# x stored by partition and routed by halves, maxima tiles 18 units ahead, six score banks in the last groups

## The chip, the cores and the metric

The kernel runs on the 8 cores of one Trainium2 chip. Each core computes 256 of the 2048 output rows, with its own copy of the weights and of the batch entry that its rows belong to; the cores do not talk to each other. The metric is the device time of the slowest core in microseconds, as the median of several runs. The engines of a core are TensorE (PE, its weight loads PEld), VectorE (DVE), ScalarE (ACT), GpSimd (POOL) and SyncE (SP), which here only issues transfers.

## What is computed

A "macaron" block in fp32: half a mixture-of-experts FFN, attention with a distance bias, half an FFN, each behind a layer norm.

```python
def ffn(x):                                    # 16 experts of width 64, the two best of each token
    r = sigmoid(x @ gate_w + gate_b)
    v, idx = top_k(r, k=2); v = v / sum(v)
    all_outputs = einsum('bsei,eid->bsed', silu(x@experts_wg) * (x@experts_wu), experts_wd)
    return x + mlp(x, shared_wg, shared_wu, shared_wd) + sum(v * take_along_axis(all_outputs, idx))
def attn(x):                                   # 16 heads of width 8, T = 1024, not causal
    scores = q @ k.T / sqrt(8) + slopes[h] * minimum(j - i, 0)
    return softmax(scores) @ v @ W_proj + b_proj
x = x + 0.5 * ffn(layernorm(x))                # x: (2, 1024, 128)
x = x + attn(layernorm(x))
x = x + 0.5 * ffn(layernorm(x))
```

## The kernel before

**Stages.** The first FFN runs over all 1024 tokens of the batch entry (the keys need them) in two halves of 512, `ffn1`; the attention over the core's own 256 queries; the last FFN over these 256, `ffn2`. All experts are computed for all tokens, and the weights of the two chosen ones multiply the hidden values. A matrix product is split into three products of fp32r parts, high x high, high x low and low x high (`PARTS2`): ScalarE's `weights_high`, `turned` and `hidden_high` write the rounded part, and VectorE's `turned_low` or GpSimd's `weights_low` and `split_hidden` subtract it.

**Order.** Every engine's program is written out by hand and runs in order; engines wait on semaphores alone. Nothing is scheduled by a tool.

**Prologue.** SP issues the loads one behind the other: x of half 0, the small `early` weights, x of half 1, the expert weights in four pieces (`PIECES`), and the rest. A norm L (`norm1[0]` and `norm1[1]` for the halves, `norm2` and `norm3` later) is `moments` on VectorE, `inverse_deviation` on GpSimd, `normalise` (on VectorE for norm 1 and 3, on ScalarE for norm 2, as x * rstd + shift), `turn` (a transpose on TensorE) and `turned`/`turned_low`. Then come the router: `logits` on TensorE and VectorE, `tanh` on ScalarE, `route` (the top two) on VectorE, `split_weights` on GpSimd (three bf16 parts), `turn_weights` on TensorE, and `weights_out` on ScalarE, which writes `wT`. TensorE fills waits with products whose result is not used: `start_clock`, `keep_clock` and `keep_warm`.

**Loop of the FFN.** `chunks` runs over n = 0 to 17: a half has a shared chunk (c = 0) and eight chunks of two experts. In step n TensorE does `gate_up(n + 2)` (six products), `weights(n + 1)` (one, which spreads the router's weights over the rows), `beside(n)` and `down(n - 2)` (three products). ScalarE does `silu_of(n + 1)` and `hidden_high(n)`, VectorE `gated_of` and `hidden_of`, GpSimd `split_hidden`.

**Attention.** There are LAST = 8 groups G (4 groups of 4 heads, first for the keys around the queries, then for the rest), each of UNITS = 8 units u; k is the unit within a group. Per unit TensorE does one `scores` (512 columns in a PSUM bank) and some `tile`s: products of all queries with 512 keys that only serve to find the row's maximum. VectorE reduces each tile. When the eight tiles of group G + 1 are done, GpSimd's `split_maxima` writes the maxima as two parts beside q, TensorE's `turn_maxima(G + 1)` transposes them, ScalarE's `maxima` copies them and GpSimd's `heads_less_top` writes the queries from which the scores then come out with the maximum already taken off. ScalarE's `exp` follows each score, and `pv(w)` takes two units with the values; after a group ScalarE's `sums` copies the sums out and `turn_sums` transposes them.

Tile b may run ahead of unit u up to this line, and a score must wait for the exp that last used its bank:

```python
ahead = min(u + LEAD + 1, 11 + 5 * u // 4, LAST * SLABS_TILES)
return bank[(2, 3)[u % 2]] if u < THIRD else bank[(5, 2, 3)[(u - THIRD) % 3]]
```

## Time and profile before

| | |
|---|---|
| median of 3 runs | 166.2 us (166.17 to 167.04) |
| profiled execution | 166.18 us, of which the span from first to last instruction 163.7 us |
| spans of the cores | 162.2 to 163.7 us, granted clock 0.985 to 1.000 |
| busy, share of the span | PE 87%, DVE 62%, POOL 56%, ACT 54% |
| stages on core 7 | prologue to 23.4, first FFN to 67.5, attention to 138.7, projection and last FFN to 163.7 us |

The profile is of core 7, the slowest. Times in it are microseconds from the span's first instruction. A line of the timeline has start, length, engine, line of the kernel, operation, what is written and read, how many, and in brackets the idle time of the engine before it and what ended it. Products of TensorE overlap, so a product of 512 columns is shown some 0.4 us long where the next starts 0.23 us later; starts say more than lengths there. A name like `probs` in the prologue stands for memory that is shared: the raw expert weights lie where the probabilities come later.

### The profile page before, as it was taken

How to read it: one execution, taken by the hardware profiler on the slowest of the kernel's cores; microseconds unless marked ns; L12 is line 12 of the kernel's file. 1: busy time of each engine (PE TensorE's matmuls, PEld its weight loads, DVE VectorE, ACT ScalarE, POOL GpSimd, SP SyncE). 2: the span in 40 equal slices, each digit the busy share in tenths (PEclk: the TensorE clock that was granted, in tenths of full speed). 3: DMA queues.
4: the chain of work that ended last, by engine and by line, in shares of the span. 5: the costliest groups of instructions: out<-in, count | busy, mean ns of one | idle time of the engine just before them, and what ended most of it. 6: DMA issues, size and time to landing. Idle time of an engine off the chain costs nothing.

```text
span 163.7 us, 2733 instructions; the slowest of 8 cores (162.2 to 163.7 us)
## 1 busy us (share of the span) xinstructions
PE 142.4 (87%) x851; PEld 93.3 (57%) x851; DVE 101.9 (62%) x290; ACT 89.1 (54%) x187; POOL 91.8 (56%) x151
## 2 busy tenths in 40 slices
PE   3979939999999999997898969798989797888981
PEld 1348626776776767755556546464544343658870
DVE  3473764996558557698956877666868111338871
ACT  3045625355644854684965565656666676404740
POOL 8449297479999559637755658663250500020760
PEclk9999996999999999999999999999999999999999
DMA  3899940000000017432022021000000000000001
GB/s 113 164 283 316 330 112 2 4 0 2 0 2 0 4 19 174 107 88 64 17 52 76 21 60 40 0 0 2 4 0 0 0 2 4 0 0 0 4 0 32
DMA packets 6413, 8.57 MB, mean 52 GB/s; under 512 B 800, under 2 KB 4320, under 8 KB 6272
## 3 DMA queue, kind: packets, MB, share of 16 engines
q1 hardware_dynamic: 6400, 8.41, 19.0%
q8 instruction: 7, 0.11, 0.3%
q14 instruction: 6, 0.05, 0.1%
HBM read 5.92 MB, written 0.13 MB: 37 GB/s over the span
## 4 chain that ended last, share of the span: by engine, by line
PE 64%; DVE 8%; DMA 7%; ACT 5%; issue 5%; POOL 5%; SPq 2%; POOLq 1%; DVEq 0%; ACTq 0%
PE psum L1113 17%; PE psum L1345 10%; PE psum L1169 9%; PE psum L1286 7%; DMA probs<-in_gate_up_dram 7%; PE psum L1325 5%; DVE top L970 3%; PE psum L1153 3%; PE psum L1188 2%; PE psum L1357 2%; PE psum L1298 2%; PE psum L1245 1%; ACT probs L755 1%; PE psum L1220 1%; POOL q_heads L525 1%
## 5 line engine op out<-in xcount | busy, mean ns | idle before, releaser
L755 ACT ACTIVATE probs<-psum 128x512 f32<-128x512 f32 x64 | 35.5, 605 | 17.9 <-PE psum L1325 11.8
L421 POOL TENSOR_TENSOR hidden_low<-hidden,hidden_high 128x512 fp32r<-128x512 f32 (+3 forms) x25 | 28.2, 1132 | 16.5 <-ACT hidden_high L701 16.3
L970 DVE TENSOR_REDUCE top<-psum 128x1 f32<-128x512 f32 x32 | 20.8, 685 | 9.0 <-PE psum L1286 8.9
L1286 PE MATMUL psum<-k_rows,q_heads 128*128 128x512 f32 x64 | 25.7, 414 | 0.0
L977 DVE CUSTOM_DVE_ANT_0 silu<-psum,decay 128x512 f32<-128x512 f32 x32 | 20.4, 686 | 5.8 <-PE psum L1286 5.8
L701 ACT ACTIVATE hidden_high<-hidden 128x512 fp32r<-128x512 f32 (+3 forms) x27 | 15.0, 558 | 13.8 <-DVE hidden L924 13.8
L924 DVE TENSOR_TENSOR hidden<-gated,psum 128x512 f32<-128x512 f32 (+1 forms) x24 | 14.3, 597 | 11.4 <-PE psum L1153 11.0
L1113 PE MATMUL psum<-xT_high,w_gate_up_high 128*128 128x512 f32 (+1 forms) x51 | 20.2, 397 | 0.0
L1325 PE MATMUL psum<-q_heads,k_rows 128*128 128x512 f32 x48 | 19.6, 439 | 0.3 <-ACT probs L755 0.3
L1113 PE MATMUL psum<-xT_high,w_gate_up_low 128*128 128x512 f32 (+1 forms) x51 | 18.9, 370 | 0.0
L1113 PE MATMUL psum<-xT_low,w_gate_up_high 128*128 128x512 f32 (+1 forms) x51 | 18.8, 368 | 0.0
L525 POOL CAST q_heads<-q_turned 32x256 fp32r<-32x256 f32 x36 | 14.3, 398 | 6.5 <-ACT q_turned L748 4.8
L1345 PE MATMUL psum<-probs,v 128*32 128x256 f32 x256 | 16.9, 385 | 0.0
L907 DVE TENSOR_TENSOR gated<-silu,psum 128x512 f32<-128x512 f32 (+1 forms) x24 | 14.1, 592 | 2.6 <-ACT silu L694 1.7
L1286 PEld LDWEIGHTS psum<-k_rows,q_heads 128*128 128x128 f32 x64 | 11.9, 188 | 5.5 <-issue 2.8
L694 ACT ACTIVATE silu<-psum 128x512 f32<-128x512 f32 (+3 forms) x27 | 13.7, 513 | 1.6 <-PE psum L1113 1.6
L1169 PE MATMUL psum<-hidden_high,w_down_high 128*128 128x512 f32 (+3 forms) x27 | 12.3, 456 | 0.0
L1325 PEld LDWEIGHTS psum<-q_heads,k_rows 128*128 128x128 f32 x48 | 8.8, 188 | 6.1 <-ACT probs L755 4.0
L547 POOL CAST q_all<-top 128x8 fp32r<-128x8 f32 x8 | 1.6, 197 | 18.1 <-DVE top L984 11.8
L1113 PEld LDWEIGHTS psum<-xT_high,w_gate_up_high 128*128 128x128 f32 x51 | 10.1, 197 | 2.0 <-issue 0.7
L556 POOL TENSOR_TENSOR probs<-probs,decay_exp 128x512 f32<-128x512 f32 x8 | 10.2, 1286 | 1.7 <-ACT probs L755 1.7
L1193 PE MATMUL psum<-wT 128*128 128x512 bf16 x28 | 8.7, 471 | 2.6 <-DVE wT L1006 2.6
(136 smaller groups left out, 258.8 us busy)
## 6 DMA issues: line engine op xcount, KB each, us to landing
decay_exp<-in_decay_exp_dram SPq DMA_DIRECT2D x1, 1024.0 KB, 13.1
decay<-in_decay_dram SPq DMA_DIRECT2D x4, 256.0 KB, 5.4
raw_rows<-keys_high SPq DMA_DIRECT2D x8, 128.0 KB, 2.6
probs<-in_gate_up_dram SPq DMA_DIRECT2D x1, 640.0 KB, 10.7
x<-in_x_dram SPq DMA_DIRECT2D x2, 256.0 KB, 4.6
probs<-in_down_dram SPq DMA_DIRECT2D x1, 512.0 KB, 8.4
q_all<-in_q_all_dram SPq DMA_DIRECT2D x1, 512.0 KB, 10.0
raw_rows<-keys_low SPq DMA_DIRECT2D x4, 128.0 KB, 2.6
```

What stands on the lines that cost most here:

```text
L421: eng.tensor_tensor(hid_parts[1][n % RING][rows, 0:F.width], hid[n % HID][rows, 0:F.width], hid_parts[0][n % RING][rows, 0:F.width].bitcas ...
L525: pool.tensor_copy(q_heads[rows, g, j], q_turned[rows, g]).then_inc(done, 1)
L701: act.activation(hid_parts[0][n % RING][rows, 0:F.width], hid[n % HID][rows, 0:F.width], ACT.Copy).then_inc(F.high_s, 1)
L755: act.activation(probs[:, w % SLOTS, 2 * pair:2 * pair + 2], score_of(u).rearrange("p (j t) -> p j t", j=2), ACT.Exp).then_inc(exp_s, 1)
L924: dve.tensor_tensor(to, gated[e % 2][:, 0:F.width], weights_of(F, e), ALU.mult).then_inc(F.hid_s, 1)
L970: dve.tensor_reduce(top[:, b:b + 1], tile_of(b), AX_X, ALU.max).then_inc(tile_free_s, 1)
L977: dve.tensor_tensor_reduce(junk[:, b % 2], tile_of(b), table, 1.0, -3.0e38, ALU.add, ALU.max, top[:, b:b + 1]).then_inc(tile_free_s, 1)
L1113: ins = pe.matmul(out, w_gu[a][:, at:at + P], xT[b][:, F.cols[s]], start=(k == 0), stop=(k == 2))
L1169: ins = pe.matmul(out_ps[:, 0:F.width], w_dn[a][rows, at:at + C], hid_parts[b][n % RING][rows, 0:F.width], start=(c == 0 and k == 0), stop ...
L1286: pe.matmul(tile_of(b), q_heads[:, g, j, i * P:(i + 1) * P], k_rows[:, g, at:at + SLAB], start=True, stop=True).then_inc(tile_s, 1)
L1325: ins = pe.matmul(score_of(u), k_rows[:, g, at:at + P], q_heads[:, g, heads].rearrange("p j t -> p (j t)"), start=True, stop=True)
L1345: ins = pe.matmul(acc_ps[j * JW:(j + 1) * JW], v_tiles[:, p * TPS + s, at:at + JW], probs[:, w % SLOTS, j], start=(s == 0), stop=(s == TPS ...
```

## The change

- x and the output lie in DRAM by partition, so that a partition's four or two tiles are one run of bytes. `early` is loaded from ScalarE's queue.
- The expert weights' first part comes in three pieces A, B and C (384, 768 and 1024 columns) in place of two of 896 and 1280; A and B are loaded ahead of x's second half. VectorE subtracts A, B and C, GpSimd the two pieces of the down weights.
- Half 0 alone goes through norm, turning, routing and the splitting of its router weights. Half 1's moments come behind half 0's route on VectorE; ScalarE normalises it (x * rstd + shift); TensorE turns it in step n = 1 of the loop and does its router products in step 3, VectorE its route behind chunk 5 (before: chunk 3).
- var_eps and the negated mean are made on VectorE. Norm 2 of half 0 comes one step earlier in the loop, and keys and queries with it.
- Idle products: 13 at the start, then two behind each of three waits, ahead of the first turn, and three more behind the turning of the router weights.
- LEAD is 18, the ramp 4/3 of a tile per unit. From unit 48 the scores use six banks. VectorE copies the sums of groups 5 to 7; the last four pv come one by one.

The three places below show the order of the instructions. On ScalarE in the prologue, before (L662 rounds weights, L666 the turned x, L676 is the router's tanh, L694 the silu, L681 writes wT, L701 the rounded hidden values):

```order
L662 ACTIVATE w_gate_up_high<-probs 128x896
L666 ACTIVATE xT_high<-psum 128x512 x2
L662 ACTIVATE w_down_high<-probs 64x128
L662 ACTIVATE w_down_high<-probs 128x1024
L662 ACTIVATE w_gate_up_high<-probs 128x1280
L676 ACTIVATE wts<-wts 128x64
L694 ACTIVATE silu<-psum 64x512
L694 ACTIVATE silu<-psum 128x512
L676 ACTIVATE wts<-wts 128x64
L694 ACTIVATE silu<-psum 128x512
L681 ACTIVATE wT<-psum 48x512
L701 ACTIVATE hidden_high<-hidden 64x512
```

The same place after (L673 rounds weights, L677 the turned x, L687 is the tanh, L705 the silu, L692 wT, L682 normalises half 1, L712 the hidden values):

```order
L677 ACTIVATE xT_high<-psum 128x512
L673 ACTIVATE w_gate_up_high<-probs 128x384
L673 ACTIVATE w_gate_up_high<-probs 128x768
L687 ACTIVATE wts<-wts 128x64
L705 ACTIVATE silu<-psum 64x512
L673 ACTIVATE w_down_high<-probs 64x128
L705 ACTIVATE silu<-psum 128x512 x2
L692 ACTIVATE wT<-psum 48x512
L673 ACTIVATE w_down_high<-probs 128x1024
L682 ACTIVATE x_n<-x,minus_mean_rstd,rstd 128x128 x4
L712 ACTIVATE hidden_high<-hidden 64x512
L673 ACTIVATE w_gate_up_high<-probs 128x1024
```

The down weights and the last piece of the expert weights went from ahead of the tanh to behind wT, and half 1's normalisation came in there.

On TensorE from the start to the first product of the experts, before (L1193 idle products, L1088 turns x_n, L1096 and L1098 the router's products):

```order
L1193 MATMUL psum<-wT 128x512 x16
L1088 MATMUL psum<-early,x_n 128x128 x4
L1193 MATMUL psum<-wT 128x512 x5
L1088 MATMUL psum<-early,x_n 128x128 x4
L1193 MATMUL psum<-wT 128x512 x7
```

and after:

```order
L1225 MATMUL psum<-wT 128x512 x19
L1114 MATMUL psum<-early,x_n 128x128 x4
L1225 MATMUL psum<-wT 128x512 x5
L1122 MATMUL psum<-w_route_parts,xT_high 128x32
L1124 MATMUL psum<-w_route_parts,xT_low 128x16
```

Half 1's turn left this place, and 19 idle products stand ahead of the first turn where 16 stood.

On TensorE about unit 48, before (L1286 tiles, L1325 scores, L1298 the turn of group 7's maxima, L1345 pv):

```order
L1286 MATMUL psum<-k_rows,q_heads 128x512
L1325 MATMUL psum<-q_heads,k_rows 128x512 x2
L1286 MATMUL psum<-k_rows,q_heads 128x512
L1325 MATMUL psum<-q_heads,k_rows 128x512 x2
L1298 MATMUL psum<-early,q_all 128x128 x2
L1345 MATMUL psum<-probs,v 32x256 x8
L1325 MATMUL psum<-q_heads,k_rows 128x512 x3
```

and after (L1365 scores, L1335 the turn of group 7's maxima, L1385 pv, L1397 the turn of a group's sums):

```order
L1385 MATMUL psum<-probs,v 32x256 x8
L1365 MATMUL psum<-q_heads,k_rows 128x512 x4
L1335 MATMUL psum<-early,q_all 128x128 x2
L1385 MATMUL psum<-probs,v 32x256 x8
L1365 MATMUL psum<-q_heads,k_rows 128x512 x3
L1397 MATMUL psum<-early,gated 128x128 x2
```

The last tiles left this place: they stand in units up to 45 now, and group 6's scores follow one another.

The diff, cut to its core:

```diff
-GU_FIRST = P + 3 * 2 * P
+GU_FIRST, GU_SECOND = P + 2 * P, P + 4 * 2 * P
...
-LEAD = 14
+LEAD = 18
...
+SIXTH = 6 * UNITS
+ACT_SUMS = 5
...
+    if u >= SIXTH:
+        return bank[(1, 7, 0, 3, 5, 2)[(u - SIXTH) % 6]]
     return bank[(2, 3)[u % 2]] if u < THIRD else bank[(5, 2, 3)[(u - THIRD) % 3]]
...
+PIECES = [piece(raw_gu[:, 0:GU_FIRST], w_gu, 0, GU_FIRST),
+          piece(raw_gu[:, GU_FIRST:GU_SECOND], w_gu, GU_FIRST, GU_SECOND - GU_FIRST),
+          piece(raw_sd, w_dn, NCH * C, C, I), piece(raw_dn, w_dn, 0, NCH * C),
+          piece(raw_gu[:, GU_SECOND:], w_gu, GU_SECOND, GU - GU_SECOND)]
...
+def weights_low(eng, n):
+    raw, high, low = PIECES[n]
+    eng.wait_ge(high_s[n], 1)
+    eng.tensor_tensor(low, raw, high.bitcast(F32), ALU.subtract).then_inc(low_s[n], 1)
...
-        sp.dma_start(early, d["early"]).then_inc(early_s, 16)
+        sp.dma_start(raw_gu[:, 0:GU_FIRST], d["gate_up"][:, 0:GU_FIRST]).then_inc(raw_s[A_], 16)
+        sp.dma_start(raw_gu[:, GU_FIRST:GU_SECOND],
+                     d["gate_up"][:, GU_FIRST:GU_SECOND]).then_inc(raw_s[B_], 16)
...
-        sp.dma_start(raw_gu[:, 0:GU_FIRST], d["gate_up"][:, 0:GU_FIRST]).then_inc(raw_s[0], 16)
...
-        sp.dma_start(raw_gu[:, GU_FIRST:], d["gate_up"][:, GU_FIRST:]).then_inc(raw_s[3], 16)
+        sp.dma_start(raw_gu[:, GU_SECOND:], d["gate_up"][:, GU_SECOND:]).then_inc(raw_s[C_], 16)
...
-            pool.wait_ge(var_s, L.nth + 1)
-            pool.tensor_scalar(var_eps[:, t], mv[:, t, 1], EPS, None, ALU.add).then_inc(eps_s, 1)
...
-        def minus_mean(s):
...
-            pool.tensor_tensor(shift[:, t], mv[:, t, 0], rstd[:, t], ALU.mult).then_inc(shift_link_s, 1)
-            pool.wait_ge(shift_link_s, s + 1)
-            pool.tensor_scalar(shift[:, t], shift[:, t], -1.0, None, ALU.mult).then_inc(shift_s, 1)
...
+        def minus_mean(L):
+            t = slice(L.tiles.start, L.tiles.stop)
+            pool.wait_ge(rstd_s, L.nth + 1)
+            pool.tensor_tensor(shift[:, t], negated[:, t], rstd[:, t], ALU.mult).then_inc(shift_s, 1)
...
-        inverse_deviation(norm1[1])
-        weights_low(0)
-        weights_low(1)
+        pool.wait_ge(xn_s, TPS)
...
-        weights_low(2)
+        inverse_deviation(norm1[1])
+        minus_mean(norm1[1])
+        weights_low(pool, SHARED_)
+        weights_low(pool, DOWN_)
         for n in range(NS * N - 1):
...
-            if n == 15:
+            if n == 14:
...
-            if n == 4:
+            if n == 5:
...
+        def normalise(L, k):
+            act.wait_ge(shift_s, L.nth)
+            for n in L.tiles[k:k + 1]:
...
+        act.dma_start(early, d["early"]).then_inc(early_s, 16)
...
-        weights_high(0)
...
-        turned(norm1[1])
-        for n in range(1, len(PIECES)):
-            weights_high(n)
+        weights_high(A_)
+        weights_high(B_)
...
+        weights_high(SHARED_)
...
-        tanh(ffn1, 1)
...
         weights_out(ffn1, 0)
+        weights_high(DOWN_)
+        for k in range(TPS):
+            normalise(norm1[1], k)
         for n in range(NS * N):
...
-            if n == 6:
+            if n == 1:
+                weights_high(C_)
+            if n == 2:
+                turned(norm1[1])
+            if n == 5:
+                tanh(ffn1, 1)
+            if n == 7:
                 weights_out(ffn1, 1)
...
+            if n == 12:
+                for k in range(TPS):
+                    normalise(norm2[0], k)
             if n == 13:
-                for k in range(TPS):
-                    normalise(0, k)
-            if n == 14:
...
-            if n == 14:
+            if n == 13:
...
-                if k == 4 and G > 0:
+                if k == 4 and 0 < G <= ACT_SUMS:
...
-        sums(LAST - 1)
...
+            t = slice(L.tiles.start, L.tiles.stop)
+            dve.wait_ge(var_s, L.nth + 1)
+            if L in norm2 or L is norm1[1]:
+                dve.tensor_scalar(negated[:, t], mv[:, t, 0], -1.0, None, ALU.mult)
+            dve.tensor_scalar(var_eps[:, t], mv[:, t, 1], EPS, None, ALU.add).then_inc(eps_s, 1)
...
+        dve.memset(wT, 0.0).then_inc(wt_zero_s, 1)
...
-        dve.memset(wT, 0.0).then_inc(wt_zero_s, 1)
-        for L in norm1:
-            moments(L)
-        for L in norm1:
-            normalise(L)
+        moments(norm1[0])
+        normalise(norm1[0])
...
-        turned_low(norm1[1])
+        weights_low(dve, A_)
+        weights_low(dve, B_)
         logits(ffn1, 0)
...
-        logits(ffn1, 1)
-        raw, high, low = PIECES[-1]
-        dve.wait_ge(high_s, len(PIECES))
-        dve.tensor_tensor(low, raw, high.bitcast(F32), ALU.subtract).then_inc(last_low_s, 1)
-        chunk(ffn1, 0)
-        for n in range(NS * N):
-            if n > 0:
-                chunk(ffn1, n)
-            if n == 3:
+        moments(norm1[1])
+        hidden_of(ffn1, 0)
+        for n in range(1, NS * N):
+            chunk(ffn1, n)
+            if n == 2:
+                weights_low(dve, C_)
+                turned_low(norm1[1])
+            if n == 4:
+                logits(ffn1, 1)
+            if n == 5:
...
-            if n in (5, 6):
-                half_normal(ffn1, n - 5)
+            if n in (6, 7):
+                half_normal(ffn1, n - 6)
...
-        for G in range(LAST - 3, LAST):
+        for G in range(ACT_SUMS, LAST):
+            dve.wait_ge(pv_s, (G + 1) * TPS)
+            dve.wait_ge(y_turned_s, G - 1)
+            dve.tensor_copy(y_sb[:, G % 2], acc_ps).then_inc(y_s, 1)
...
+            if F is ffn1 and n == 0:
+                pe.wait_ge(low_s[A_], 1)
             if c == 0:
...
-            if at == GU_FIRST:
-                pe.wait_ge(last_low_s, 1)
+            if F is ffn1 and s == 0 and at == GU_FIRST:
+                pe.wait_ge(low_s[B_], 1)
+            if F is ffn1 and s == 0 and at == GU_SECOND:
+                pe.wait_ge(low_s[C_], 1)
             depth = 2 if F is ffn1 else DEPTH2
...
-            if n < 2:
-                pe.wait_ge(low_s, n + 2)
+            if n == 0:
+                pe.wait_ge(low_s[SHARED_], 1)
+            if n == 1:
+                pe.wait_ge(low_s[DOWN_], 1)
...
-            if n == 14:
+            if n == 13:
...
-            if n == 6:
+            if n == 1:
+                pe.wait_ge(ffn1.wt_s, 1)
+                turn(norm1[1])
+            if n == 3:
+                logits(ffn1, 1)
+            if n == 7:
...
-            if n == 14:
+            if n == 13:
...
-                pe.wait_ge(exp_s, score_before(u) + 1)
+                if SIXTH <= u < SIXTH + 3:
+                    pe.wait_ge(tile_free_s, LAST * SLABS_TILES - 2 + u - SIXTH)
+                else:
+                    pe.wait_ge(exp_s, score_before(u) + 1)
             if s == 0:
...
-        start_clock(16)
+        start_clock(13)
+        pe.wait_ge(x_in_s[0], 16)
+        start_clock(2)
+        pe.wait_ge(stats_s, 1)
+        start_clock(2)
+        pe.wait_ge(rstd_s, 1)
+        start_clock(2)
...
         start_clock(5)
-        turn(norm1[1])
-        start_clock(7)
...
         logits(ffn1, 0)
-        pe.wait_ge(low_s, 1)
         gate_up(ffn1, 0)
-        logits(ffn1, 1)
         gate_up(ffn1, 1)
...
-        pe.wait_ge(ffn1.z_s, NS)
...
+        keep_warm(3)
         chunks(ffn1, before, beside, turn_query)
...
-                ahead = min(u + LEAD + 1, 11 + 5 * u // 4, LAST * SLABS_TILES)
+                ahead = min(u + LEAD + 1, 11 + 4 * u // 3, LAST * SLABS_TILES)
                 for b in range(done, ahead):
...
-                if k % 4 == 3 and u > 3:
+                if k % 4 == 3 and 3 < u < LAST * UNITS - 1:
...
+                if u == LAST * UNITS - 3:
+                    pv(LAST * TPS - 4)
+                if u == LAST * UNITS - 1:
+                    pv(LAST * TPS - 3)
                 if k == 6 and G > 0:
...
-    out = nc.dram_tensor("out_0_dram", (OWN, C), F32, kind="ExternalOutput").ap()
-    tiled = "(n p) c -> p n c"
-    build_program(nc, d, d["x"].rearrange(tiled, p=P), out.rearrange(tiled, p=P))
+    out = nc.dram_tensor("out_0_dram", (P, NI * C), F32, kind="ExternalOutput").ap()
+    tiled = "p (n c) -> p n c"
...
-    own = {"x": x[core // SHARING][order_of(core)], **positions(core), **shared}
+    own = {"x": by_partition(x[core // SHARING][order_of(core)]), **positions(core), **shared}
```

## Rows read from the trace of the kernel before

**Rows 1.** The page: busy times, the chain by engine, two groups of instructions.

```profile
PE 142.4 (87%) x851; PEld 93.3 (57%) x851; DVE 101.9 (62%) x290; ACT 89.1 (54%) x187; POOL 91.8 (56%) x151
...
PE 64%; DVE 8%; DMA 7%; ACT 5%; issue 5%; POOL 5%; SPq 2%; POOLq 1%; DVEq 0%; ACTq 0%
...
L701 ACT ACTIVATE hidden_high<-hidden 128x512 fp32r<-128x512 f32 (+3 forms) x27 | 15.0, 558 | 13.8 <-DVE hidden L924 13.8
```

**Rows 2.** Chain that ended last, in order of time: start, length, what.

```profile
15.80 1.27 ACT w_gate_up_high L662
```

**Rows 3.** Timeline of all engines, 2 to 23 us.

```profile
2.58 5.75 PE L1193 MATMUL psum<-wT 128*128 128x512 bf16 x16 [2.58 <-DVE wT L1006]
...
5.87 1.04 POOL L489 TENSOR_TENSOR rstd<-var_eps,half_power 128x4 f32<-128x4 f32 x1
...
6.83 1.01 PEld L1193 LDWEIGHTS psum<-wT 128*128 128x128 bf16 x5 [0.28 <-issue]
...
8.80 1.09 DVE L865 TENSOR_SCALAR x_n<-x,mean_var,rstd 128x128 f32<-128x128 f32 x4
...
9.27 1.01 PE L1088 MATMUL psum<-early,x_n 128*128 128x128 f32 x4 [0.93 <-DVE x_n L865]
...
10.49 0.95 ACT L662 ACTIVATE w_gate_up_high<-probs 128x896 fp32r<-128x896 f32 x1 [5.70 <-DMA probs<-in_gate_up_dram]
...
13.03 0.37 PE L1096 MATMUL psum<-w_route_parts,xT_high 128*128 128x32 f32 x1
...
16.98 0.24 ACT L676 ACTIVATE wts<-wts 128x64 f32<-128x64 f32 x1
...
19.55 1.48 DVE L1020 TENSOR_TENSOR w_gate_up_low<-probs,w_gate_up_high 128x1280 fp32r<-128x1280 f32 x1
19.57 1.61 POOL L410 TENSOR_TENSOR sigmoid<-wts,inv 128x64 f32<-128x64 f32 x1
...
22.36 0.38 PE L1107 MATMUL psum<-identity_bf,wts_parts 128*48 128x128 bf16 x4 [2.29 <-POOL wts_parts L415]
```

**Rows 4.** Stretches: length, busy time of each engine (instructions), granted clock, DMA share, GB/s.

```profile
23.42:31.92 8.50, 8.50 (x29) 5.70 (x30) 5.58 (x23) 3.93 (x7) 6.14 (x5) 0.80 0.01 3
31.92:34.25 2.33, 2.33 (x12) 1.72 (x10) 1.94 (x4) 1.12 (x2) 0.49 (x1) 1.00 0.00 0
...
109.61:117.14 7.53, 6.92 (x56) 3.90 (x53) 5.37 (x10) 4.90 (x11) 2.45 (x8) 1.00 0.01 3
...
124.69:138.74 14.05, 11.74 (x108) 5.80 (x104) 3.44 (x12) 9.38 (x21) 2.77 (x9) 1.00 0.01 2
```

**Rows 5.** Waits of TensorE: us in total, times, longest.

```profile
PE psum L1298 <- POOL q_all L549: 5.2, 6, 1.3
```

**Rows 6.** GpSimd's second instruction of `split_weights`: ns min/median/max, starts.

```profile
L410 POOL TENSOR_TENSOR sigmoid<-wts,inv x2: 288/948/1609, 19.6 to 35.7; 128x64 f32<-128x64 f32 x2
```

**Rows 7.** Timeline of the first FFN, 48 to 56 us.

```profile
48.53 2.53 POOL L421 TENSOR_TENSOR hidden_low<-hidden,hidden_high 128x512 fp32r<-128x512 f32 x2
...
49.47 0.87 DVE L853 BATCH_NORM_STATS2 stats<-x 128x6 f32<-128x128 f32 x4
...
53.22 1.65 ACT L671 ACTIVATE x_n<-x,minus_mean_rstd,rstd 128x128 f32<-128x128 f32 x4
...
55.72 0.60 PE L1088 MATMUL psum<-early,x_n 128*128 128x128 f32 x4
```

**Rows 8.** Timeline of the attention, from unit 18 to the last pv.

```profile
96.43 0.41 PE L1298 MATMUL psum<-early,q_all 128*128 128x128 f32 x2 [1.26 <-POOL q_all L549]
...
104.43 0.41 PE L1298 MATMUL psum<-early,q_all 128*128 128x128 f32 x2 [1.15 <-POOL q_all L549]
...
130.24 1.59 ACT L755 ACTIVATE probs<-psum 128x512 f32<-128x512 f32 x3
...
136.81 1.93 PE L1345 MATMUL psum<-probs,v 128*32 128x256 f32 x32
```

47 lines of the change are left out of this document (22 added, 25 removed).

## The prediction

> **What bounds the kernel now.** I read the page first. TensorE is busy 87% of the span and carries 64% of the chain that ended last; no other engine carries over 8% [rows 1]. So the time is TensorE's work plus what it waits for, and the three stages have to be read apart. In the *prologue* the chain runs through the last quarter of the expert weights: ScalarE copies it at 15.80 [rows 2], and only behind it in ScalarE's queue stands the router's tanh (16.98). From there go VectorE's top two, GpSimd's split of the router weights and TensorE's turning of them at 22.36, after an idle time of 2.29 us [rows 3]. In the *first FFN* the loop is TensorE's own: a chunk of ten products takes 2.33 us, 0.233 each [rows 4]. In the *attention* TensorE waits six times, 5.2 us in all, for GpSimd to split the column maxima of the next group of heads [rows 5], because the maxima tiles are issued 14 units ahead and VectorE has only just reduced the last of a group when TensorE wants to turn it. After the last tile a unit still costs 14.05/16 = 0.88 us [rows 4], with a third of the products gone: three score banks, with pv between, leave ScalarE and TensorE waiting on one another.
>
> **The change, part by part.** The profiled execution took 166.18 us (span 163.7 and 2.5 around it), the median is 166.2; the sum is made on the span.
>
> *Routing of the first half.* Before, x_n of half 0 starts at 8.80, because both halves' moments stand ahead of it on VectorE, although rstd is done at 6.91 [rows 3]. After, it can run from 6.95 to 8.04 even if x lands no earlier; a longer run per partition can only help. But TensorE has 19 idle products ahead of the turn. Before, they went at 0.425 us until 6.83, 4.25 us after the first at 2.58, and five in 1.01 us then [rows 3]. VectorE now zeroes wT first, so the first starts some 1.0 us earlier, at 1.55: ten slow to 5.8, nine at 0.233 to 7.9. The turn stands at 7.9 to 8.5; each of the four added waits is over by then. ScalarE's copy and VectorE's low part take 0.6 to 0.7 each, the router's products start at 10.0 (before 13.03 [rows 3]) and end at 11.1. ScalarE meanwhile rounds A and B, at 1.27 us for 1280 columns [rows 2] some 0.5 and 0.8 us, VectorE splits them (1.48 us for 1280 [rows 3], so 0.5 and 0.9) by 11.5. ScalarE needs B at 9.7. Ahead of it and with it 912 KB have to land, where before 1040 KB had when ScalarE began on its first weights at 10.49 [rows 3]; at that rate B is there at 9.2, so I cost the landing at nothing, and at 1 us if it is not. Router sums 0.5, tanh at 12.05 (before 16.98 [rows 3]), top two 2.0: chosen weights at 14.35.
>
> *GpSimd's split of the router weights* took 2.8 us from its second instruction at 19.57 to the turn at 22.36, and that instruction alone 1.61, while VectorE ran its 1.48 us subtraction of two SBUF tensors beside it [rows 3]; the same instruction for half 1 took 0.288 [rows 6]. After, VectorE runs the moments of half 1 beside it. That this pair does not collide I read from half 0's second norm: GpSimd's two low parts of 512 columns take 2.53 us together, 1.27 each, though VectorE's statistics run beside them from 49.47 to 50.34 [rows 7]. So I take 1.5 us, with the old 2.8 as the far bound, and the turn of the weights stands at 16.05 instead of 22.36: 6.3 us. The Trainium skill (GPSIMD Engine Reference, Key points) says that GpSimd shares its SBUF interfaces with VectorE, and contends with VectorE instructions in a two-port mode or with two SBUF inputs. The slow instruction agrees for two inputs [rows 3]. If the statistics ran in a two-port mode the rule would let the split take up to the old length and the sum would lose 1.3.
>
> *What is late next.* The six idle products and three more now cover the waits, so TensorE should not repeat the stretch at a granted 0.80 [rows 4]; I book nothing for it, since other queues set the pace there. ScalarE has wT at 17.05 and then, in order, the high parts of DOWN (1.0), four normalisations of half 1 (1.65, as for half 0 [rows 7]), hidden 0 (0.6), C (1.0), hidden 1 (0.6), silu 3 (0.6; by the page's mean [rows 1]): 22.5. VectorE splits C until 22.6, then the turned half 1 (0.7), then waits and does gated 3 (0.7): 24.4. The up product of chunk 5 waits for that, hidden 3 is ready at 25.1, then weights (0.23), the router's products of half 1, which TensorE did before while it waited anyway (1.0), and the down product (0.7). Chunk 6 then starts at 27.1 against 31.92 [rows 4]: 4.8 of the 6.3 are left. VectorE has slack after that (1.4 of 2.33 us per chunk), and the route of half 1 (2.0) fits.
>
> *Norm 2 a chunk earlier.* Before, x_n is complete at 54.87 and TensorE wants it at 55.72 [rows 7]; one chunk earlier TensorE wants it at 53.4, and the two GpSimd instructions that are gone return only some 0.6. ScalarE stands waiting for the shift with hidden 12 behind it. I book a stall of 0.8. The keys gain a chunk, but the tiles after them go at VectorE's pace, so nothing comes of it. First FFN: 4.8 - 0.8 = 4.0 us, from 2.5 (slow split) to 5.5 (no stall, x earlier).
>
> *Maxima 18 ahead.* The first of the six waits stays, since up to unit 4 both formulas issue the same tiles. The wait of 1.26 at 96.43 shrinks by one unit (0.9), that of 1.15 at 104.43 goes [rows 8]. The other four waits are 5.2 - 2.4 = 2.8, or 0.7 each; the first stays, the two in groups 4 and 5 go (1.3), the last I count in the tail. That is 3.35 us. What would be late next is TensorE itself: a group of 7.53 [rows 4] less about 0.8 is its 8 scores, 8 tiles, two pv pairs and two turns back to back, and the exps it needs are done by then, if by a narrow margin. Four tiles move into units 10 to 24: four times 0.233, 0.9 us back. Group gain 2.4.
>
> *Six banks, sums on VectorE, pv one by one.* From unit 48 TensorE has about 10 us of work left and ScalarE 16 exps at 1.59/3 = 0.53 [rows 8], 8.5 us, and one copy instead of two per group. With 0.6 to the first exp, 0.65 from the last to the end of its pv (before, two pairs of pv in 1.93 us stood behind the last score [rows 8]), and about 0.8 for the heads of the last group, which GpSimd delivers only after ScalarE's copy, that is 10.9 against 14.05: 3.1. Bounds: 1.0, if the heads hold the scores, to 3.8. VectorE's copies of the sums have nothing ahead of them, for its tiles end at unit 46. Attention: 2.4 + 3.1 = 5.5.
>
> *The rest.* var_eps on VectorE saves a hop in the last norm (0.1), the store in runs twice as long some 0.2: 0.3.
>
> Sum: 4.0 + 5.5 + 0.3 = 9.8 us; a span of 153.9 and a time of 156.4.
>
> **Rivals.** *(1) ScalarE's queue eats the first FFN's gain.* Between wT and silu 3 it now holds 4.7 us of weights and normalisations that stood ahead of the router before. For it: the 1.5 us that I already give back there. Against: chunk 6 would have to start 4 us later than the steps above give. Only attention and the rest remain: 166.2 - 5.8 = 160.4. *(2) The attention groups keep their period.* TensorE is busy 6.92 of 7.53 us of a group [rows 4]; where the maxima no longer hold it, an exp or a freed tile does, and only the tail is gained: 166.2 - 4.0 - 3.1 - 0.3 + 0.5 for the moved tiles = 159.3. For it: the narrow margin on the exps. Against: the waits are plainly put down to GpSimd [rows 8]. *(3) Neither part delivers* but the tail: 163.1. *(4) Slower:* TensorE falls to its lower level, 1.2 GHz, when it waits for the four x_n of half 1 behind the turn of the weights, and stays there through the first FFN. Such a fall is in the trace: granted 0.80 on the mean of 8.5 us [rows 4] after the idle 2.29 us [rows 3], that is some 3.4 us at 1.2 GHz. A product then costs 0.425 instead of 0.233, a chunk of ten 1.9 us more; from five chunks on this outweighs the 9.8, and with eight the time is 171. Against: the wait at that turn is about 0.9 us, as long as the one at 9.27 [rows 3], after which the products went on at full pace, and the old fall was over before the second chunk. The Trainium skill (TensorE: Matmul & The Clock Gate, Part 1) says that the clock falls to half when the engine has been idle and comes back when it has been busy; this trace agrees, by the same rows.
>
> **How the numbers follow.** The forecast gets 0.58, rival 1 0.14, rival 2 0.17, rival 3 0.05, rival 4 0.03, and 0.03 that no change can be measured. The predicted time is the forecast's, 156.4. The bounds of the terms (4.0: 2.5 to 5.5; 5.5: 3 to 7) give 153.5 to 160.4; taking in rivals 1 and 2 the range is 153.5 to 161.0. It leaves out rivals 3 and 4 and what may lie below: 0.13 to 0.15. A measurement of this kernel tells about 0.5% from no change; by that, faster 0.94, same 0.03, slower 0.03.
>
> **What would show it.** In the changed profile: tanh near 12 and the turn of the router weights near 16; GpSimd's sigmoid instruction of half 0 near 0.3 us; chunk 6's products from 27 and the granted clock 1.00 through the first FFN; one wait of TensorE for x_n at norm 2; the waits of the maxima's turn for GpSimd near 1 us in all; groups 4 and 5 near 6.7 us; from unit 48 to the last pv under 11. I am wrong if VectorE's split of C is later than 24, if the groups stay at 7.5 with exps as the releaser, or if the products go at 0.42 past 30.

## The result, and the profile after

| | before | after |
|---|---|---|
| median | 166.2 us | 156.55 us (156.47 to 156.98) |
| ratio | | 0.9415, 95% interval 0.9379 to 0.9451 |
| span of the profiled execution | 163.7 us | 154.4 us |
| forecast | | 156.4 us, range 153.5 to 161.0 |

Every time in this text is a median that leaves out the executions that a lower clock on some cores made over 1.5% longer.

The time is the forecast's, almost to the digit, but the terms of the sum are not: one was too small by 3.0 us, and a loss of 2.1 us that the forecast had ruled out took most of that back. The view to look at first is the spans of the cores.

```profile
core 0: 152.3 us, clock 0.991
...
core 3: 154.4 us, clock 1.000
core 4: 154.2 us, clock 0.993
...
core 7: 152.2 us, clock 0.993
```

Two cores are 2 us longer than the six others, at no lower clock. In the four executions 2, 1, 3 and 2 of the eight cores are (154.1 to 154.9 us, the rest 151.7 to 152.5), and not the same cores. Since the metric is the slowest core, every execution pays for it.

The timeline of core 3, prologue and the start of chunk 6, answers to [rows 3, 4]:

```profile
6.83 0.87 DVE L876 BATCH_NORM_STATS2 stats<-x 128x6 f32<-128x128 f32 x4 [4.29 <-DMA x<-in_x_dram]
7.03 0.22 ACT L784 ACTIVATE w_route_parts<-early 128x16 fp32r<-128x16 f32 x1 [4.36 <-DMA early<-in_early_dram]
9.52 1.11 DVE L888 TENSOR_SCALAR x_n<-x,mean_var,rstd 128x128 f32<-128x128 f32 x4 [1.20 <-POOL rstd L507]
9.54 0.61 PE L1225 MATMUL psum<-wT 128*128 128x512 bf16 x2 [1.17 <-POOL rstd L507]
14.23 0.26 ACT L687 ACTIVATE wts<-wts 128x64 f32<-128x64 f32 x1 [1.44 <-DVE wts L901]
16.85 0.29 POOL L430 TENSOR_TENSOR sigmoid<-wts,inv 128x64 f32<-128x64 f32 x1
18.58 0.40 PE L1133 MATMUL psum<-identity_bf,wts_parts 128*48 128x128 bf16 x4
...
29.24 0.39 PE L1139 MATMUL psum<-xT_high,w_gate_up_high 128*128 128x512 f32 x1
```

The same kernel in the same execution on core 7:

```profile
4.37 0.87 DVE L876 BATCH_NORM_STATS2 stats<-x 128x6 f32<-128x128 f32 x4 [1.83 <-DMA x<-in_x_dram]
...
7.06 1.12 DVE L888 TENSOR_SCALAR x_n<-x,mean_var,rstd 128x128 f32<-128x128 f32 x4 [1.20 <-POOL rstd L507]
...
12.02 0.26 ACT L687 ACTIVATE wts<-wts 128x64 f32<-128x64 f32 x1 [1.44 <-DVE wts L901]
...
16.37 0.40 PE L1133 MATMUL psum<-identity_bf,wts_parts 128*48 128x128 bf16 x4
...
27.01 0.40 PE L1139 MATMUL psum<-xT_high,w_gate_up_high 128*128 128x512 f32 x1
```

On core 7 the steps of the forecast (in brackets) stand where it put them: x_n at 7.06 (6.95), tanh at 12.02 (12.05), the turn of the router weights at 16.37 (16.05), chunk 6 at 27.01 (27.1). On core 3 the statistics of x start 2.46 us later, and every step behind them is 2.2 to 2.5 us later, down to chunk 6.

The attention, by windows (start and end, length, then the busy time of PE, PEld, DVE, ACT and POOL, the granted clock, the busy share of the DMA engines and GB/s). First the stretch from the turn of group 0's maxima to that of group 7's, in the kernel before:

```profile
73.48:127.54 54.06, 46.97 (x340) 28.38 (x340) 39.78 (x101) 34.40 (x74) 29.86 (x64) 1.00 0.10 25
```

And after: the same stretch, then one period of the groups and the end from unit 48 to the last pv, which answer to [rows 4]:

```profile
71.81:120.12 48.31, 46.38 (x340) 28.86 (x340) 40.15 (x103) 32.53 (x70) 29.41 (x62) 1.00 0.11 28
...
107.93:114.66 6.73, 6.73 (x53) 3.98 (x52) 5.41 (x11) 4.78 (x12) 2.46 (x8) 1.00 0.00 0
119.09:129.61 10.52, 10.52 (x106) 5.36 (x102) 2.33 (x8) 9.42 (x20) 2.35 (x7) 1.00 0.01 2
```

TensorE has the same 340 instructions in the long stretch and is busy as long as before, 46.4 against 47.0 us. What is gone is idle time: 7.1 us before, 1.9 after. No wait of TensorE for the column maxima is left where there were six [rows 5]:

```profile
L1335 PE MATMUL psum<-early,q_all x16: 270/272/329, 71.8 to 120.2; 128*128 128x128 f32 x16
its engine sat idle before it (us, times) until:
who waited for it (us, times):
```

The end takes 10.52 in place of 14.05 us [rows 4]. Of these 3.5 us, 0.86 are the last of the six waits and 0.47 two tiles that stood in this window before and now come earlier; 2.2 are the end's own.

### The profile page after: what moved, and what is told of

Read it like the earlier page. It is cut to its first block, busy times and chain, and to the rows that moved or that the text cites. A ratio compares the mean times of both kernels' runs of the same rounds, so it can differ in the third digit from the quotient of the medians.

```text
span 154.4 us, 2735 instructions; the slowest of 8 cores (151.7 to 154.4 us)
## 1 busy us (share of the span) xinstructions
PE 141.2 (91%) x850; PEld 92.0 (60%) x850; DVE 105.8 (69%) x299; ACT 89.2 (58%) x189; POOL 87.8 (57%) x144
## 4 chain that ended last, share of the span: by engine, by line
PE 60%; DVE 5%; ACT 4%; POOL 3%; issue 2%; POOLq 1%; DVEq 0%; ACTq 0%
PE psum L1385 10%; PE psum L1323 10%; PE psum L1139 9%; PE psum L1365 8%; PE psum L1201 6%; PE psum L1220 3%; PE psum L1361 2%; PE psum L1183 2%; PE psum L1397 2%; DVE hidden L947 1%; PE psum L1277 1%; PE psum L1335 1%; POOL rstd L507 1%; PE psum L1252 1%; POOL q_heads L535 1%
## 5 line engine op out<-in xcount | busy, mean ns | idle before, releaser
L441 POOL TENSOR_TENSOR hidden_low<-hidden,hidden_high 128x512 fp32r<-128x512 f32 (+3 forms) x25 | 28.9, 1158 | 16.0 <-ACT hidden_high L712 15.8
L993 DVE TENSOR_REDUCE top<-psum 128x1 f32<-128x512 f32 x32 | 20.3, 681 | 3.0 <-PE psum L1323 2.8
L712 ACT ACTIVATE hidden_high<-hidden 128x512 fp32r<-128x512 f32 (+3 forms) x27 | 14.9, 556 | 11.9 <-DVE hidden L947 11.9
L1139 PE MATMUL psum<-xT_high,w_gate_up_high 128*128 128x512 f32 (+1 forms) x51 | 19.7, 386 | 0.6 <-DVE w_gate_up_low L421 0.4
L1365 PE MATMUL psum<-q_heads,k_rows 128*128 128x512 f32 x48 | 19.2, 438 | 0.0
L1139 PE MATMUL psum<-xT_low,w_gate_up_high 128*128 128x512 f32 (+1 forms) x51 | 18.2, 357 | 0.0
L1139 PE MATMUL psum<-xT_high,w_gate_up_low 128*128 128x512 f32 (+1 forms) x51 | 18.2, 357 | 0.0
L1385 PE MATMUL psum<-probs,v 128*32 128x256 f32 x256 | 17.1, 385 | 0.0
L705 ACT ACTIVATE silu<-psum 128x512 f32<-128x512 f32 (+3 forms) x27 | 13.9, 514 | 2.4 <-PE psum L1139 2.3
L507 POOL TENSOR_TENSOR rstd<-var_eps,half_power 128x4 f32<-128x4 f32 (+1 forms) x5 | 4.8, 952 | 13.1 <-DVE var_eps L870 13.0
L1365 PEld LDWEIGHTS psum<-q_heads,k_rows 128*128 128x128 f32 x48 | 8.7, 188 | 5.7 <-ACT probs L766 4.1
L1225 PE MATMUL psum<-wT 128*128 128x512 bf16 x24 | 7.7, 465 | 3.7 <-DVE wT L1028 1.5
```

What stands on the lines that cost most here:

```text
L441: eng.tensor_tensor(hid_parts[1][n % RING][rows, 0:F.width], hid[n % HID][rows, 0:F.width], hid_parts[0][n % RING][rows, 0:F.width].bitcas ...
L712: act.activation(hid_parts[0][n % RING][rows, 0:F.width], hid[n % HID][rows, 0:F.width], ACT.Copy).then_inc(F.high_s, 1)
L993: dve.tensor_reduce(top[:, b:b + 1], tile_of(b), AX_X, ALU.max).then_inc(tile_free_s, 1)
L1139: ins = pe.matmul(out, w_gu[a][:, at:at + P], xT[b][:, F.cols[s]], start=(k == 0), stop=(k == 2))
L1365: ins = pe.matmul(score_of(u), k_rows[:, g, at:at + P], q_heads[:, g, heads].rearrange("p j t -> p (j t)"), start=True, stop=True)
L1385: ins = pe.matmul(acc_ps[j * JW:(j + 1) * JW], v_tiles[:, p * TPS + s, at:at + JW], probs[:, w % SLOTS, j], start=(s == 0), stop=(s == TPS ...
```

## The experiments

The question was how much each part gives, since a sum that comes out right can hide two errors, and why some cores get x late.

**The attention part alone, and the maxima alone**, put into the kernel before.

```diff
-LEAD = 14
+LEAD = 18
...
-                        ahead = min(u + LEAD + 1, 11 + 5 * u // 4, LAST * SLABS_TILES)
+                        ahead = min(u + LEAD + 1, 11 + 4 * u // 3, LAST * SLABS_TILES)
```

That is `maxima_only`; `attention_only` has beside it the six banks, VectorE's last sums and the finer pv, word for word as in the change.

> The kernel before with the attention part alone: maxima tiles 18 units ahead on the ramp 11 + 4u/3, six score banks from unit 48, the last sums on VectorE, pv one by one at the end. By the forecast's term (5.5 us) the time is 160.7. By the two profiles, in which the stretch from the first score to the last pv went from 63.4 to 55.0 us, it is about 158: the term was too small. The rival is that part of those 8 us belongs to the earlier start, that is to work of GpSimd and VectorE left over from the first FFN; then the time stays above 160 and some of the waits for the column maxima are still in the trace.

> The kernel before with the lead of the maxima tiles alone (18 units instead of 14, ramp 11 + 4u/3). By the forecast 3.35 us of waits go and 0.9 us of moved tiles come back: 163.8, groups 4 and 5 near 6.7 us instead of 7.53, and the waits of TensorE for GpSimd at the turn of the maxima near 1 us in all instead of 5.2. If the groups are held by an exp or a freed tile instead (rival 2), 166.2 or a little above. If all six waits go, as the profile of the changed kernel lists none, about 162, less what the unit lengths after the last tile give back.

Measured: 158.1 us (ratio 0.9498, 0.9456 to 0.9541) and 160.84 us (0.9664, 0.9622 to 0.9706), with before at 166.23 beside them. So the attention is worth 8.1 us, the maxima 5.4 of them and the end 2.7. The turns of the maxima in `maxima_only`, with the idle time ahead of them (none is listed; before: [rows 5]):

```profile
L1298 PE MATMUL psum<-early,q_all x16: 270/272/324, 73.1 to 122.1; 128*128 128x128 f32 x16
its engine sat idle before it (us, times) until:
who waited for it (us, times):
  ACT q_turned L748: 0.8, 1
```

The times carry the scatter of the prologue from core to core; the stretch from the turn of group 0's maxima to the last pv does not. Here it is for before, `maxima_only` and `attention_only`:

```profile
73.48:138.74 65.26, 56.77 (x438) 33.10 (x437) 41.10 (x107) 41.77 (x90) 32.21 (x71) 1.00 0.08 21
73.12:133.21 60.09, 56.46 (x438) 33.52 (x437) 41.25 (x107) 41.41 (x90) 32.26 (x71) 1.00 0.09 23
72.99:130.84 57.85, 55.90 (x438) 33.44 (x437) 42.25 (x109) 41.55 (x89) 32.28 (x71) 1.00 0.10 24
```

On all eight cores it is within 0.1 us of these lengths, and 57.8 in the changed kernel. (From the first score to the last pv the changed kernel takes 55.9 us, not the 55.0 of the expectation.) So the maxima give 5.2 us, the whole of the six waits, the end gives 2.2, and neither depends on the prologue; the rival of an earlier start is out. The other 0.5 us of the end lies outside the span: an execution takes about 2.4 us more than its longest span in the kernel before and in `maxima_only`, 1.9 in `attention_only`. Why is open. The rest of the change adds 158.1 - 156.55 = 1.55 us.

**Why x is late on some cores.** Two edits of the load could do it, each undone by itself on the changed kernel. `x_by_token`:

```diff
-    build_program(nc, d, d["x"].rearrange(tiled, c=C), out.rearrange(tiled, c=C))
+    build_program(nc, d, d["x"].rearrange("(n p) c -> p n c", p=P), out.rearrange(tiled, c=C))
...
-        own = {"x": by_partition(x[core // SHARING][order_of(core)]), **positions(core), **shared}
+        own = {"x": x[core // SHARING][order_of(core)], **positions(core), **shared}
```

> The changed kernel with x read by token again (512 B to a run, as before) instead of by partition (2 KB to a run); all else as changed. In the four executions of the changed kernel one to three cores of eight are 2.2 us longer (154.1 to 154.9 against 151.7 to 152.5), and in the profiled one those two cores have x of the first half at 6.7 to 6.8 us instead of 4.4 to 4.8. If the longer runs cause that, no core is late here, all spans are near 152 and the time is 154.3. If the second queue causes it (the early weights issued by ScalarE beside x), or the memory that eight cores read from at once, cores are late as often as before and the time stays at 156.5.

`early_on_sync`:

```diff
                 sp.dma_start(x[:, 0:TPS], x_in[:, 0:TPS]).then_inc(x_in_s[0], 16)
+                sp.dma_start(early, d["early"]).then_inc(early_s, 16)
...
-                act.dma_start(early, d["early"]).then_inc(early_s, 16)
```

> The changed kernel with the issue of the early weights back on SyncE, right behind x of the first half, as the kernel before has it; x by partition as changed. If the second queue beside x makes x late on some cores, no core is late here and the time is 154.3. If the longer runs or the memory do it, one to three cores of eight stay 2.2 us longer and the time is 156.5. The early weights themselves land some 0.5 us later, which costs nothing while x_n is later than they are.

Measured: 154.69 us (154.5 to 154.9) and 154.43 us (154.29 to 154.49), and in both not one of 32 cores over 152.8 us. Undoing either is enough, so neither theory of a single cause holds: in these runs x is late only where a run of 2 KB per partition goes beside a second queue. What the DMA engines moved from 3 to 4 us in the changed kernel, on core 0 and then on core 3 (last number):

```profile
3.00:4.00 1.00, 1.00 (x4) 0.31 (x3) 0.00 (x0) 0.00 (x0) 1.00 (x2) 1.00 0.99 338
```

```profile
3.00:4.00 1.00, 1.00 (x4) 0.31 (x3) 0.00 (x0) 0.00 (x0) 1.00 (x2) 1.00 0.88 144
```

The engines are nearly as busy on the late core (0.88 against 0.99) and move less than half; over the five microseconds from 1 to 6 us it is 576 against 949 KB. And it is not x alone: the early weights and piece A take 6.3 and 6.8 us there, 4.0 and 4.3 on core 0.

Both undone, on `early_on_sync` (the first diff of the two above):

> On early_on_sync: x read by token again (512 B to a run), so that both suspects of the late x are back as they were before. In the two runs with one of them undone no core was late, so none is late here. If the longer run per partition helps in itself, as the forecast supposed, x of the first half lands later here than in early_on_sync (statistics at 3.5 to 4.8, mean 3.95) and the time is 154.6 to 155. If the length of the run is worth nothing, 154.4.

Measured: 154.38 us, no core over 152.6. The statistics of half 0 start at 3.74 to 4.41, in `early_on_sync` at 3.53 to 4.80. The long run per partition is worth nothing in time.

Is it that the two queues start together? Two kernels on the changed one, of which the second makes the move that the first failed to make:

```diff
-                act.dma_start(early, d["early"]).then_inc(early_s, 16)
                 act.wait_ge(fill_s, 1)
                 act.activation(small[:, 1:2], small[:, 0:1], ACT.Silu)
+                act.dma_start(early, d["early"]).then_inc(early_s, 16)
```

> The changed kernel (156.5 us) with one move: ScalarE issues the early weights behind its table load, at about 2.3 us instead of 0.73, where it now coincides with SyncE's issue of x at 0.74. x stays by partition and the early weights stay on ScalarE's queue. The late cores went away both with x by token and with the early weights on SyncE. If it is the two queues starting at once that makes x late on some cores, no core is late here and the time is 154.4 to 155 (the early weights land at 5 to 6 us, the turn wants them at 7.5 to 8). If a second queue beside a long run is enough at any time, one to three cores of eight stay 2.2 us longer: 156.5.

```diff
+                act.wait_ge(wt_zero_s, 1)
                 act.dma_start(early, d["early"]).then_inc(early_s, 16)
```

> The changed kernel (156.5 us) with one move: ScalarE issues the early weights only when VectorE has zeroed wT, at about 1.5 us. In early_on_scalar_later the issue stood behind the table load in the code but left at 0.92, 0.18 us behind x, and four of eight cores were late; so that move was too small to tell. If the two queues starting within the first microsecond make x late on some cores, no core is late here and the time is 154.4 to 155. If a second queue beside the long run of x is enough, whenever it starts before x has landed (4 us), one to four cores of eight stay 2.2 us longer and the time is 156.5.

In the first the load left ScalarE's queue at 0.92 us, and four cores were late (156.65 us, from one execution). In the second it left at 1.43, and the time was 156.5 us; in five of six executions one or two cores were at 153.9 us or more. Its cores 0 and 3, statistics of x:

```profile
3.82 0.88 DVE L877 BATCH_NORM_STATS2 stats<-x 128x6 f32<-128x128 f32 x4 [1.28 <-DMA x<-in_x_dram]
```

```profile
7.03 0.87 DVE L877 BATCH_NORM_STATS2 stats<-x 128x6 f32<-128x128 f32 x4 [4.49 <-DMA x<-in_x_dram]
```

So the coincidence of the two issues is not needed; a second queue that starts while x is under way is enough. Why the engines then move so little, and why only on some cores, stays open. The Trainium skill (DMA: Bandwidth & Descriptors, Issuing engines are not separate DMA queues) says that transfers issued by different engines run on the same 16 DMA engines and interleave, so that a second issuer only saves issuing time. The runs agree in that the second queue brought nothing, and show that it can also cost 2 us.

**Norm 2 where it was** (on `early_on_sync`): ScalarE's four normalisations, the turn, the keys and the query go back by one chunk.

```diff
-                    if n == 12:
+                    if n == 13:
                         for k in range(TPS):
                             normalise(norm2[0], k)
...
-                    if n == 13:
+                    if n == 14:
                         pe.wait_ge(ffn1.wt_s, NS)
                         turn(norm2[0])
```

> Made on the variant with the early weights issued by SyncE (early_on_sync, 154.4 us), as the three beside it. Norm 2 of the first half goes back by one chunk, to where the kernel before had it (ScalarE's normalisations, TensorE's turn, keys, query). The forecast booked a stall of 0.8 us for having it a chunk earlier and no gain: by that 153.6. The trace of early_on_sync shows no idle time of TensorE ahead of this turn: by that the stall is not there and the time is 154.4. The rival is that the keys a chunk earlier let the first heads start earlier: then it is slower here, by up to a chunk's length of work at the seam, 155.5.

Measured: 153.84 us (153.76 to 154.01); `early_sync_x_by_token` and `idle_in_one_piece`, run beside it, took 154.38 and 154.49. TensorE's turn in `early_on_sync` and in `norm2_later`, each with the product behind it:

```profile
49.20 1.08 PE L1114 MATMUL psum<-early,x_n 128*128 128x128 f32 x4
50.04 0.48 PE L1139 MATMUL psum<-xT_high,w_gate_up_high 128*128 128x512 f32 x1
```

```profile
51.52 0.60 PE L1114 MATMUL psum<-early,x_n 128*128 128x128 f32 x4
51.87 0.48 PE L1139 MATMUL psum<-xT_high,w_gate_up_high 128*128 128x512 f32 x1
```

The turn takes 0.84 us of the row in the one and 0.35 in the other: a chunk earlier TensorE follows ScalarE from one normalised tile to the next. The stall is there, 0.5 us and not 0.8, and it stands inside the turn, where no wait is listed ahead of it. The difference of the times, 0.6 us, is smaller than what I called measurable. But the stretch from the first product with the router's weights to the turn of group 0's maxima is 52.1 us on every core of `early_on_sync` and 51.6 on every core of `norm2_later`: the 0.5 us of the rows. This is the fastest kernel of the study, 2.7 us ahead of the changed one.

**The idle products** (on `early_on_sync`), first in one piece of 16 as before, then none at all.

```diff
-                start_clock(13)
-                pe.wait_ge(x_in_s[0], 16)
-                start_clock(2)
-                pe.wait_ge(stats_s, 1)
-                start_clock(2)
-                pe.wait_ge(rstd_s, 1)
-                start_clock(2)
+                start_clock(16)
```

> On early_on_sync: the idle products ahead of the first turn in one piece of 16, as before, in place of 13 and three pairs behind the waits for x, its statistics and rstd. TensorE is then through with them at about 7.1 us and waits until 7.5 to 8 for x_n. If that little does not lower its clock (the wait of 0.93 us at 9.27 in [rows 3] did not), the time is 154.4, or up to 0.5 less where the pairs stood ahead of the turn. If the four waits are what keeps the clock up, the granted clock falls below 1.00 in the stretch from 8 to 20 us and the time is 155.5 to 157.

> On early_on_sync: none of the 33 idle products of the prologue (19 ahead of the first turn, 5 behind it, 6 and 3 around the turn of the router weights); the four waits stay. Rival 4 of the forecast holds that TensorE at its lower level, 1.2 GHz, for long in the first FFN would cost more than the change brings: a product at 0.425 instead of 0.233 us makes a chunk of ten 1.9 us longer. Without the idle products the engine starts the router's products at its lower level. If it comes up after some us of work, as in [rows 4] (granted 0.80 on the mean of 8.5 us), the time is 156 to 158; if it is up by the time the second chunk starts, within 155 of the 154.4; if it stays down through the FFN, 165 and more.

Measured: 154.49 us, no difference, and 156.81 us (156.57 to 157.13), 2.4 us more. Without them, on core 3, the slowest (a stretch by windows, then products by the timeline):

```profile
14.00:17.00 3.00, 3.00 (x9) 2.32 (x8) 2.83 (x25) 1.39 (x3) 0.90 (x4) 1.00 1.03 337
```

```profile
11.28 0.36 PE L1122 MATMUL psum<-w_route_parts,xT_high 128*128 128x32 f32 x1 [1.61 <-DVE xT_low L893]
...
17.81 0.63 PE L1139 MATMUL psum<-xT_low,w_gate_up_high 128*128 128x512 f32 x1
18.24 0.63 PE L1139 MATMUL psum<-xT_high,w_gate_up_high 128*128 128x512 f32 x1
18.66 0.57 PE L1139 MATMUL psum<-xT_high,w_gate_up_low 128*128 128x512 f32 x1
19.08 0.40 PE L1139 MATMUL psum<-xT_low,w_gate_up_high 128*128 128x512 f32 x1
```

The products stand 0.43 us apart to 19.08, as the idle ones do in the first microseconds of the other runs, and 0.23 from 20.95 on. By that pitch, at which the products also go in the stretch granted 0.80 of [rows 4], the engine is at its lower level, 1.2 GHz, though the column of the granted clock shows 1.00. It had been at work from 11.28 on when it rose. On the seven other cores the pitch fell to 0.23 between 14 and 17 us. So the idle products are worth 2.4 us in the time of the slowest core; on the mean of the eight cores the first product with the router's weights comes 1.5 us later without them (18.5 against 17.0). The three waits that split them are worth nothing.

**Half 1 normalised by VectorE** (on `early_on_sync`), to see whether ScalarE's queue sets the start of the first FFN.

```diff
-                for k in range(TPS):
-                    normalise(norm1[1], k)
...
-                    chunk(ffn1, n)
+                    gated_of(ffn1, n) if n % N > 0 else None
+                    if n == 1:
+                        normalise(norm1[1])
+                    hidden_of(ffn1, n)
```

> On early_on_sync: the second half normalised by VectorE, between gated 1 and hidden 1, not by ScalarE. ScalarE's queue loses 1.65 us ahead of hidden 0 and the rounding of the last quarter of the weights, VectorE's gains 1.1. By rival 1 of the forecast, of which 1.5 us were booked, ScalarE's queue sets the start of the last quarter's products: then its low part is done some 1.3 us earlier (23.33 in early_on_sync), the pitch of chunks 3 to 5 gets nearer 2.33 and the time is 153.1 to 153.8. If VectorE is what sets that stretch (its split of the last quarter took 1.75 us beside GpSimd), the time stays at 154.4 or rises to 155.

Measured: 156.25 us, with one or two cores at 153.6 to 154.6 and the rest at 151.1 to 152.3, as long as in `early_on_sync`. The six other cores tell about ScalarE's queue. VectorE's split of C, on core 3 of `early_on_sync` (with GpSimd's three low parts beside it) and then of this run:

```profile
20.97 4.76 POOL L441 TENSOR_TENSOR hidden_low<-hidden,hidden_high 64x512 fp32r<-64x512 f32 x3
...
21.59 1.74 DVE L421 TENSOR_TENSOR w_gate_up_low<-probs,w_gate_up_high 128x1024 fp32r<-128x1024 f32 x1 [1.06 <-ACT w_gate_up_high L674]
```

```profile
20.00 1.61 DVE L421 TENSOR_TENSOR w_gate_up_low<-probs,w_gate_up_high 128x1024 fp32r<-128x1024 f32 x1
```

So ScalarE's queue did hold C: VectorE stood idle 1.06 us for it, and counted from the first product with the router's weights the split is now through 1.2 us earlier. But chunk 6 comes only 0.17 us earlier (9.34 in place of 9.51 us behind that product), because the next limit is close. On such a core (core 3) TensorE then waits for GpSimd's low parts (first row below; 0.6 in `early_on_sync`). On the long cores it waits for VectorE (second row, core 0):

```profile
PE psum L1202 <- POOL hidden_low L441: 1.4, 3, 0.8
```

```profile
PE psum L1184 <- DVE hidden L945: 2.6, 3, 2.2
```

The normalisations and GpSimd's subtraction on core 3, and then on core 0:

```profile
16.83 1.34 DVE L886 TENSOR_SCALAR x_n<-x,mean_var,rstd 128x128 f32<-128x128 f32 x4
...
18.13 2.40 POOL L421 TENSOR_TENSOR w_down_low<-probs,w_down_high 128x1024 fp32r<-128x1024 f32 x1 [0.81 <-ACT w_down_high L674]
```

```profile
17.41 3.40 DVE L886 TENSOR_SCALAR x_n<-x,mean_var,rstd 128x128 f32<-128x128 f32 x4
...
18.35 2.37 POOL L421 TENSOR_TENSOR w_down_low<-probs,w_down_high 128x1024 fp32r<-128x1024 f32 x1 [0.46 <-ACT w_down_high L674]
```

Where GpSimd's 2.37 us instruction gets in before VectorE's last normalisation, that one ends only with it: the four take 3.40 us in place of 1.34, one of them 2.39 in place of 0.34. The Trainium skill (SBUF — State Buffer, Who interferes with whom) says that, where VectorE runs in a two-port mode, whichever of the two starts first holds the ports that they share for its whole instruction while the other waits. Core 0 agrees, where GpSimd started 0.06 us ahead of the last normalisation; on core 3 the four were all but through when GpSimd started, and nothing was held up. In which mode VectorE ran no run shows.

**Three banks** (on `early_on_sync`): the scores keep three banks to the end.

```diff
-SIXTH = 6 * UNITS
+SIXTH = 8 * UNITS
```

> On early_on_sync (154.4 us): the scores keep three banks to the end; the last sums stay on VectorE and pv one by one. Attention alone gave 8.0 us and the maxima alone 5.2, so the end of the attention is worth 2.8. If the six banks carry that, because with three of them a score waits for the exp three units back while pv stands between, the time is 156.4 to 157.2 and TensorE waits for exps (probs) in the last two groups. If moving the sums off ScalarE and the finer pv carry it, it stays within 154.4 to 155.

Measured: 155.78 us, 1.4 more than `early_on_sync`, between the two expectations. The stretch from the turn of group 0's maxima to the last pv is 59.2 us on every core in place of 57.8, and TensorE waits for exps again:

```profile
PE psum L1365 <- ACT probs L767: 0.6, 2, 0.3
```

So the six banks carry 1.4 of the 2.2 us that the end gives within the span; the sums moved to VectorE and the finer pv carry the other 0.8 together, and the 0.5 us outside the span, which stay with three banks (155.76 us against a longest span of 153.9). They were not tried apart.

## Why the prediction was right, and where it was not

| term | forecast | measured |
|---|---|---|
| prologue, first FFN and rest, x as early as before | 4.3 | 158.10 - 154.43 = 3.7 |
| x of half 0 late on some cores | 0 | 154.43 - 156.55 = -2.1 |
| maxima 18 ahead | 2.4 | 166.23 - 160.84 = 5.4 |
| six banks, sums, pv | 3.1 | 160.84 - 158.10 = 2.7 |
| sum | 9.8 | 9.7 |

The first row carries the scatter of single cores; the means of the eight spans in the two profiles, 155.6 and 151.7 us, give 3.9.

- *Routing of half 0.* "it can run from 6.95 to 8.04 even if x lands no earlier; a longer run per partition can only help": the step that failed. The long run brings nothing by itself, and beside ScalarE's queue x is 2 us late on one core of four. The move of the early weights to that queue I had not costed at all. "Each of the four added waits is over by then" fell with it (the change adds three): on core 3 TensorE sat in them for 0.74, 0.30 and 1.17 us. Where x is on time, the times hold to about 0.4 us.
- *GpSimd's split*: 0.29 us for the second instruction, not 1.61, with VectorE's statistics beside it; 1.73 us from there to the turn of the weights for 1.5. The rule of the Trainium skill (GPSIMD Engine Reference, Key points) on two SBUF inputs agrees, since the statistics have one; the case that it left open, statistics that hold the shared ports, did not occur. But the collision did not go away, it moved to VectorE's split of C, which has two SBUF inputs: GpSimd's three low parts beside it took 4.77 us where one alone takes 1.29, 0.9 more than three of them, and the steps have neither that nor the longer split of C.
- *What is late next.* The chain of steps to chunk 6 came out (27.01 for 27.1): the turn of the weights was 0.3 us late, and the way from there 0.4 us shorter. ScalarE's queue does hold C, as the steps have it, but it is not alone: 1.65 us taken out of it moved chunk 6 by 0.17, since GpSimd is as late. C's split took 1.74 us beside GpSimd, not the 1.2 that the steps allow. Rival 1 is out; the pieces that it counts as 4.7 us come to 3.65 by the prediction's own list.
- *Norm 2*: 0.5 us of stall for 0.8.
- *Maxima.* The mis-sized term. "Four tiles move into units 10 to 24: four times 0.233, 0.9 us back" was wrong: tiles that move take the place of waits and leave later units, so TensorE's work in the stretch is the same 340 instructions and nothing is paid. The first wait, which I kept, is filled too (the two formulas part at unit 3 already, 14 tiles against 15), and the last one (0.86), which I booked to the end, belongs here. Six waits of 5.2 us [rows 5] were the answer as they stood. Rival 2 is out: TensorE is busy all of 6.73 us in a group.
- *The end*: 10.52 us for 10.9. The 3.1 us of the forecast hold the last wait and the two tiles that moved, 1.3 together, which the runs give to the maxima.
- *The rest*: from the last pv to the end of the span 24.8 us in place of 25.0, so 0.2 for 0.3; no run shows its two parts by themselves.
- *The time around the span*, which the prediction keeps at 2.5 us, is 2.1 (1.9 with the early weights on SyncE's queue, so that 0.2 of the 2.1 us of the loads lie there): the span itself came out at 154.4 us for 153.9.
- *Rival 4* did not happen: with the idle products the pitch is 0.23 from chunk 0 on. Without them the lower level lasted to 19 us and cost 2.4 us, far from the 14.6 by which the rival stood above the forecast.

That the total was right is luck: 3.0 us too little for the maxima stood against 2.1 us for the loads that were not booked and 1.0 us too much in the two other terms.

## What to carry to other kernels

When work is moved from behind a wait to ahead of it, on the engine that waits, take the whole wait as the gain, if what comes next is not late itself; charge nothing for the move unless the engine had no idle time where the work goes. One case here bears this out. On several cores read the spans of all of them before any timeline: a loss that strikes one core in four shows in every execution's time, and a single core's profile does not tell it from a loss of the kernel. A small load on a second queue is not free beside the load that the start waits for; behind it on the same queue it cost nothing here. And where taking work out of a queue brings less than the wait that it ended, look for the engine that is late just behind it.
